# A decoder layer on one core: norm inputs centred by TensorE, squares summed on ScalarE, GpSimdE work in quarters, new orders

## The diff under test

- A matrix "centre" (identity minus 1/128) is loaded. x and the gated output of the recurrence are both multiplied by it and summed in PSUM in the place of the GpSimdE addition and the plain transpose, Wo, bo and W2 are multiplied by it once, so the inputs of all three norms have mean zero.
- The means and variances of VectorE go; ScalarE squares each tile of 128 with a running sum, for all three norms. The norms become a multiplication by one factor per token.
- For attention units 3 and 4, TensorE adds the residual in PSUM and the VectorE addition goes.
- GpSimdE scales the primitives in quarters, splits the keys by group with a signal for each, and does it in another order.
- Three matmuls on zeros stand ahead of and among the first real ones.
- VectorE works the convolution tap by tap, with the keys taken behind the first sequence; all four orders are new, and ScalarE loads two more activation tables.

The core of the diff (the semaphores, the tiles, the later part of the orders, which is shuffled in the same manner, and the packing of the inputs are cut):

```diff
+            sp.dma_start(w[:, 2:], wpack[:, 2:]).then_inc(ld["w2"], 16)
             sp.dma_start(kvp_rows[:], kvpack).then_inc(ld["kv"], 16)
-            sp.dma_start(w[:, 2:], wpack[:, 2:]).then_inc(ld["w2"], 16)
...
-            sp.dma_start(bor[:], bo.partition_broadcast(P)).then_inc(ld["bo"], 16)
+            sp.dma_start(cen[:], centre).then_inc(ld["cen"], 16)
...
+            def warm():
+
+                pe.wait_ge(s_zero, 1)
+                mm(bank[6], zero[:], zero[:, 0:1].to_broadcast([P, 512]), start=True, stop=True)
...
             def compose_w1(k):
+                if k % QT == 0:
+                    pe.wait_ge(s_a1w, k // QT + 1)
                 if k == 0:
-                    pe.wait_ge(s_a1w, 1)
                     pe.wait_ge(s_kl, 1)
...
+            def centre_wo():
+                pe.wait_ge(ld["w2"], 16)
+                pe.wait_ge(ld["vec"], 16)
+                pe.wait_ge(ld["cen"], 16)
+                pe.wait_ge(s_vt, 1)
+                mm(DB[:, 0:D], w[:, W_O], cen[:], start=True, stop=True)
+                mm(DB[:, D:2 * D], vec[:, V_BO:V_BO + 1].to_broadcast([P, P]), cen[:], start=True,
+                   stop=True).then_inc(s_wops, 1)
+
             def turn_w2():
+
                 pe.wait_ge(s_w2t, 1)
                 for j in range(FT):
-                    last = nc.tensor.transpose(MB[:, j * P:(j + 1) * P], w2t[:, j * P:(j + 1) * P], idn[:])
+                    last = mm(MB[:, j * P:(j + 1) * P], w2t[:, j * P:(j + 1) * P], cen[:], start=True, stop=True)
                 last.then_inc(s_w2ps, 1)
 
-            def turn_r1(b):
-                pe.wait_ge(s_r1, b + 1)
+            def turn_x(b):
+
                 if b == 0:
-                    pe.wait_ge(ld["id"], 16)
+                    pe.wait_ge(ld["cen"], 16)
                     pe.wait_ge(s_kl, 1)
                 if b >= 2:
                     pe.wait_ge(s_x1n, b - 1)
                 for i in range(TPB):
-                    last = nc.tensor.transpose(bank[4 + b % 2][:, i * P:(i + 1) * P],
-                                               xc[:, b, i * P:(i + 1) * P], idn[:])
+                    mm(bank[4 + b % 2][:, i * P:(i + 1) * P], xc[:, b, i * P:(i + 1) * P], cen[:],
+                       start=(i == 0), stop=False)
+
+            def turn_hy(b):
+                pe.wait_ge(s_hy, b + 1)
+                for i in range(TPB):
+                    last = mm(bank[4 + b % 2][:, i * P:(i + 1) * P], yy[:, b, i * P:(i + 1) * P], cen[:],
+                              start=False, stop=(i == TPB - 1))
                 last.then_inc(s_r1ps, 1)
 
             def turn_ln1(b):
                 pe.wait_ge(s_x1n, b + 1)
                 if b == 0:
-                    pe.wait_ge(s_vt, 1)
+                    pe.wait_ge(ld["id"], 16)
+                    pe.wait_ge(s_wo, 1)
...
+            def residual(u):
+                b, first, n = UNITS[u]
+                pe.wait_ge(s_on, u + 1)
+                pe.wait_ge(s_x1b, b + 1)
+                t = b * TPB + first
+                mm(pair(u)[1][:, 0:n * P], idn[:], x1n[:, t:t + n].rearrange("p n d -> p (n d)"), start=True, stop=False)
+
             def project(u):
                 pe.wait_ge(s_ont, u + 1)
                 for i in range(UNITS[u][2]):
-                    last = mm(pair(u)[1][:, i * P:(i + 1) * P], onT[:, i * P:(i + 1) * P], w[:, W_O], start=True, stop=True)
+                    last = mm(pair(u)[1][:, i * P:(i + 1) * P], onT[:, i * P:(i + 1) * P], wob[:, 0],
+                              start=u not in PE_RES, stop=u not in PE_RES or i == UNITS[u][2] - 1)
                 last.then_inc(s_rps, 1)
 
...
+            warm()
+            warm()
             branch_x(0)
+            warm()
             branch_y(0)
-            branch_x(1)
             branch_y(1)
             branch_y(2)
+            keys()
+            branch_x(1)
             branch_x(2)
             branch_x(3)
-            keys()
+            values()
+            gate_a(0)
+            branch_y(3)
             gate_x(0)
-            branch_y(3)
-            gate_a(0)
-            values()
+            turn_x(0)
+            turn_x(1)
+            centre_wo()
+            compose_w1(0)
             gate_x(1)
             gate_a(1)
-            gate_a(2)
-            gate_x(2)
-            gate_a(3)
-            gate_x(3)
-            compose_w1(0)
             compose_w1(1)
             compose_w1(2)
+            gate_x(2)
+            gate_a(2)
             compose_w1(3)
             compose_w1(4)
             compose_w1(5)
             compose_w1(6)
+            gate_a(3)
+            gate_x(3)
             compose_w1(7)
             compose_w1(8)
-            turn_r1(0)
             compose_w1(9)
+            turn_hy(0)
             compose_w1(10)
             compose_w1(11)
             compose_w1(12)
             compose_w1(13)
-            turn_r1(1)
+            turn_hy(1)
+            turn_x(2)
+            turn_ln1(0)
             compose_w1(14)
             compose_w1(15)
-            turn_ln1(0)
-            compose_w2(0)
-            turn_r1(2)
             stack_q0(0)
             stack_q0(1)
             stack_q0(2)
-            stack_q0(3)
-            turn_ln1(1)
+            compose_w2(0)
             compose_w2(1)
             compose_w2(2)
+            stack_q0(3)
             scores(0, 0)
+            turn_x(3)
+            turn_ln1(1)
+            turn_hy(2)
+            scores(0, 1)
             project_q(1)
-            scores(0, 1)
-            turn_r1(3)
             compose_w2(3)
             compose_w2(4)
+            scores(1, 0)
             compose_w2(5)
-            scores(1, 0)
+            compose_w2(6)
+            turn_ln1(2)
             scores(1, 1)
-            turn_ln1(2)
-            compose_w2(6)
             compose_w2(7)
             project_q(2)
+            turn_scores(0, 0)
             compose_w2(8)
-            compose_w2(9)
             scores(2, 0)
             scores(2, 1)
-            turn_scores(0, 0)
...
+            def take_wo():
+                act.wait_ge(s_wops, 1)
+                nc.scalar.copy(wob[:].rearrange("p i d -> p (i d)"), DB[:, 0:2 * D]).then_inc(s_wo, 1)
+
+            def squares(n):
+
+                if n < B:
+                    act.wait_ge(s_r1ps, n + 1)
+                    src = [bank[4 + n % 2][:, i * P:(i + 1) * P] for i in range(TPB)]
+                else:
+                    u = n - B
+                    src = ln2_in(u)
+                    act.wait_ge(s_rps if u in PE_RES else s_r2, u + 1)
+                if n > 0:
+                    act.wait_ge(s_sq, n)
+                for i, x in enumerate(src):
+                    last = fn(junk[:, i], x, ACT.Square, accum_out=ssq[:, n, i:i + 1])
+                last.then_inc(s_sq, 1)
+
             def root_ln(n):
 
-                act.wait_ge(s_var, n + 1)
-                fn(rs[:, n % 2], mv[:, n % 2, :, 1], ACT.Ln, bias=epsc[:]).then_inc(s_lnv, 1)
+                act.wait_ge(s_const, 2)
+                act.wait_ge(s_sq, n + 1)
+                fn(rs[:, n], ssq[:, n], ACT.Ln, scale=1.0 / D, bias=epsc[:]).then_inc(s_lnv, 1)
 
             def root_exp(n):
                 act.wait_ge(s_lnv, n + 1)
-                fn(rs[:, n % 2], rs[:, n % 2], ACT.Exp, scale=-0.5).then_inc(s_rs, 1)
+                fn(rs[:, n], rs[:, n], ACT.Exp, scale=-0.5).then_inc(s_rs, 1)
 
             def ln1(b):
-                act.wait_ge(s_rstd, b + 1)
+                act.wait_ge(s_rs, b + 1)
                 for i in range(TPB):
-                    last = fn(x1n[:, b * TPB + i], bank[4 + b % 2][:, i * P:(i + 1) * P], ACT.Identity,
-                              scale=rs[:, b % 2, i:i + 1], bias=nb[:, b % 2, i:i + 1])
+                    last = fn(x1n[:, b * TPB + i], bank[4 + b % 2][:, i * P:(i + 1) * P], ACT.Copy,
+                              scale=rs[:, b, i:i + 1])
                 last.then_inc(s_x1n, 1)
 
...
             def ln2(u):
                 b, first, n = UNITS[u]
                 if u < 2:
-                    act.wait_ge(s_rstd, B + u + 1)
+                    act.wait_ge(s_rs, B + u + 1)
                 else:
                     act.wait_ge(s_rstd_late, u - 1)
-                for i in range(n):
-                    last = fn(x2n[:, b * TPB + first + i], r2[:, first + i], ACT.Identity, scale=rs[:, u % 2, i:i + 1],
-                              bias=nb[:, u % 2, i:i + 1])
+                for i, x in enumerate(ln2_in(u)):
+                    last = fn(x2n[:, b * TPB + first + i], x, ACT.Copy, scale=rs[:, B + u, i:i + 1])
                 last.then_inc(s_x2n, 1)
 
...
+            def squares3(u):
+                act.wait_ge(s_r3, u + 1)
+                if u >= 1:
+                    act.wait_ge(s_sq3, u)
+                if u >= 2:
+                    act.wait_ge(s_rstd3, u - 1)
+                for i in range(UT):
+                    last = fn(junk3[:, i], rr[:, u % 2, i], ACT.Square, accum_out=ssq3[:, u % 2, i:i + 1])
```

(217 more changed lines are left out.)

377 lines of the change are left out of this document (169 added, 208 removed).

## The computation

```python
def _layernorm(x, axis=-1, eps=1e-05):
    m = jnp.mean(x, axis=axis, keepdims=True)
    v = jnp.var(x, axis=axis, keepdims=True)
    return (x - m) / jnp.sqrt(v + eps)
...
x1 = jnp.einsum('btd,dh->bth', x, w_x) + b_x
xp = jnp.pad(x1, ((0, 0), (TW - 1, 0), (0, 0)))
x2 = sum((conv_w[i] * xp[:, i:i + T, :] for i in range(TW))) + conv_b
gate_x = sigmoid(x2 @ gi_w + gi_b);  gate_a = sigmoid(x2 @ ga_w + ga_b)
log_a = -8.0 * gate_a * softplus(a_param);  a = exp(log_a)
_, h = associative_scan(combine, (a, gate_x * x2 * sqrt(1 - exp(2 * log_a))), axis=1)
out = h * gelu(x @ w_y + b_y)
...
attn = softmax(clip((q @ k.T) * scale, -CLAMP, CLAMP));  return (attn @ v) @ Wo + bo
...
W = einsum('k,kir,kro->io', softmax(top_k logits), A_sel, B_sel)     # for W1 and for W2
h = jax.nn.gelu(x @ W1);  return h @ W2
...
x = _layernorm(x + _L0_attn_ref(x, ...), axis=-1)
x = _layernorm(x + _L0_xattn_ref(x, ctx_768, ...), axis=-1)
x = _layernorm(x + _L0_ffn_ref(x, ...), axis=-1)
```

## The kernel as it stood

| | |
|---|---|
| time, median of 2 runs | 177.38 us (176.49 to 178.27) |
| profiled execution's own time | 175.25 us |
| its span in the profile | 173.5 us |
| TensorE busy | 147.2 us (85%) |
| VectorE busy | 129.9 us (75%) |
| ScalarE busy | 110.9 us (64%) |
| GpSimdE busy | 70.1 us (40%) |

### One profiled run, no edit

One profiled execution on the slowest core, in us unless ns is written; L12 is line 12 of the kernel. 1 busy time (PEld: TensorE's weight loads), 2 busy tenths in 40 slices (PEclk: granted clock), 3 DMA queues, 4 the chain that ended last, 5 costly groups with the idle time before them and its releaser, 6 DMA issues.

```text
span 173.5 us, 2540 instructions
## 1 busy us (share of the span) xinstructions
PE 147.2 (85%) x820; PEld 94.7 (55%) x820; DVE 129.9 (75%) x291; ACT 110.9 (64%) x204; POOL 70.1 (40%) x84
## 2 busy tenths in 40 slices
PE   0999960598975999999999689989879999999970
PEld 0446510243432455676749674773766477778870
DVE  0577999999995879597988899889894046454643
ACT  2669887490445756686859776985897873545500
POOL 3006280599999925234223230222225004223422
PEclk9999995579999999999999999999999999999996
DMA  3899999960000003424412430000000001111012
GB/s 108 254 343 435 416 434 427 431 209 16 2 0 0 4 0 91 105 63 106 95 30 61 107 80 0 0 4 0 0 0 4 2 0 30 34 32 32 17 43 60
DMA packets 7512, 17.67 MB, mean 102 GB/s; under 512 B 1755, under 2 KB 4187, under 8 KB 6731
## 3 DMA queue, kind: packets, MB, share of 16 engines
q1 hardware_dynamic: 7499, 17.52, 30.1%
HBM read 12.79 MB, written 1.05 MB: 80 GB/s over the span
## 4 chain that ended last, share of the span: by engine, by line
PE 55%; POOL 12%; ACT 9%; issue 2%; DVE 1%; POOLq 0%; DVEq 0%
PE ps L508 11%; PE ps L581 8%; PE ps L565 8%; PE ps L427 7%; PE ps L528 7%; POOL ks L1584 6%; PE ps L484 4%; ACT ab L906 3%; POOL xc L1571 3%; ACT a L917 2%; PE ps L550 2%; PE ps L466 2%; ACT aa L942 2%; PE ps L470 1%; POOL vhat L1597 1%
## 5 line engine op out<-in xcount | busy, mean ns | idle before, releaser
L1609 POOL TENSOR_SCALAR ab<-ab 128x360 f32<-128x360 f32 x16 | 17.7, 1108 | 47.7 <-DVE ab L1297 47.7
L1283 DVE TENSOR_REDUCE mx<-ps 128x12 f32<-128x924 f32 (+1 forms) x32 | 24.0, 791 | 7.7 <-PE ps L484 7.6
L508 PE MATMUL ps<-idn,ab 128*128 128x128 f32 x192 | 25.4, 275 | 3.8 <-ACT ab L906 3.8
L508 PEld LDWEIGHTS ps<-idn,ab 128*128 128x128 f32 x192 | 21.5, 141 | 10.4 <-ACT ab L906 7.3
L1297 DVE SCALAR_TENSOR_TENSOR ab<-ps,mc 128x924 f32<-128x924 f32 (+1 forms) x32 | 24.0, 791 | 0.4
L417 PE MATMUL ps<-ab 128*128 128x512 f32 x32 | 16.6, 673 | 7.8 <-issue 7.8
L1584 POOL TENSOR_TENSOR ks<-kst,hm 128x308 fp32r<-128x308 f32 x16 | 15.8, 1018 | 6.3 <-DVE kst L1209 6.3
L484 PE MATMUL ps<-ks,qs 128*128 128x308 f32 (+1 forms) x80 | 16.7, 335 | 0.4 <-DVE ab L1297 0.4
L906 ACT ACTIVATE ab<-ab 128x872 f32<-128x872 f32 x16 | 14.9, 931 | 2.6 <-DVE ab L1297 2.6
L917 ACT ACTIVATE a<-ps 128x512 f32<-128x512 f32 x24 | 13.2, 598 | 4.5 <-PE ps L508 4.5
L565 PE MATMUL ps<-yy,w 128*128 128x512 f32 (+1 forms) x40 | 16.0, 516 | 0.0
(11 more groups left out here) (123 smaller groups left out, 295.6 us busy)
## 6 DMA issues: line engine op xcount, KB each, us to landing
ab<-in_b SPq DMA_DIRECT2D x2, 2048.0 KB, 15.5
a<-in_a2T SPq DMA_DIRECT2D x2, 2048.0 KB, 25.3
qs<-gx SPq DMA_DIRECT2D x24, 64.0 KB, 2.0
qs<-uu SPq DMA_DIRECT2D x24, 64.0 KB, 2.0
xc<-in_xT SPq DMA_DIRECT2D x4, 256.0 KB, 4.1
ab<-in_a1T SPq DMA_DIRECT2D x1, 1024.0 KB, 9.1
b2s<-in_b SPq DMA_DIRECT2D x1, 1024.0 KB, 14.7
out<-gx SPq DMA_DIRECT2D x8, 128.0 KB, 1.8
```

The lines of the kernel that those rows point to most:

```text
L508: last = nc.tensor.transpose(o[:, n * P:(n + 1) * P], z[:, t % NZ, lo:lo + P], idn[:])
L1283: v.tensor_reduce(heads(mx, part), score_part(part), AX_X, ALU.min).then_inc(s_top, 1)
L1609: g.tensor_scalar(zz, zz, 0.0, None, ALU.max).then_inc(s_c1, 1)
```

## A guess before measuring

The prediction took TensorE to bound the kernel; 5 + 2.5 + 1.5 + 1 - 3.0 gave 7.0 us won, from 177.4 to about 170.4 us, range 165.5 to 175.5.

## Measured

Change in run time: -3.9%.

The kernel after takes 168.39 us (median of 11 runs, 166.80 to 169.48) against 176.05 us before (10 runs, 173.57 to 178.27, measured in turn). Some executions of each kernel are slower than the rest at a lower granted clock, and the ratio compares the others alone, whose means are 168.2 and 175.1 us: 0.961, 95% interval 0.955 to 0.967, or 6.9 us.

What follows compares the result with a forecast made beforehand.

Steps and rivals of the forecast that it cites:

- the early keys: Front: keys taken after three convolution taps let TensorE compose W1 near 23 us, ending a 7.8 us wait; 5 us counted.
- the slow clock: Front: the 32 matmuls of W1 average 673 ns against 596 in W2, as the clock need not fall; 2.5 us.
- TensorE's idle time: Whole kernel: TensorE is busy for 147.2 of 173.5 us, and its idle time is what the change can win.
- GpSimdE's addition: Before the first norm: TensorE's waits for this addition are 3.4 us, of which 1.5 us were counted as won.
- TensorE's new work: Sixteen more 128-wide matmuls, the centring of Wo and two residuals: about 2.7 us of TensorE against the gain.
- The middle: Between 95 and 130 us, where TensorE idles 4.7 us: VectorE loses statistics, ScalarE gets squares; 1 us won.
- the rival: ScalarE, loaded with 20 us more, becomes the limit between 50 and 130 us: 180 us; slower by over 2% given 0.06.
- The end: At the very end two squares take the place of two statistics, 0.3 us lost.

## Looking back

### Why the time was right and its main reason wrong

**The main cause.** The change gains 6.9 us (ratio 0.961, 0.955 to 0.967) because the statistics leave VectorE and GpSimdE's additions leave the way to the first norm, in orders that use the freed time. Neither half wins alone: the new orders with the old norm arrangement took 178.52 us (ratio 1.018), the old orders with the new norms 176.76 us (1.012). Together they take 168.39. Each single part matters: with the statistics put back on VectorE alone the kernel took 174.57 us (0.998), with the additions back on GpSimdE alone 172.69 us (0.988), and with the recurrence of the last sequences put back ahead of the first scores 173.89 us (0.998).

**How the statistics cost.** VectorE takes the maximum of every tile of scores and then shifts the scores by it. Between the first and the last of these shifts it is busy for 58 of 65 us. The new orders move the last sequence's recurrence, 2.6 us of VectorE, from ahead of the first scores into that stretch. With the statistics gone it still lasts 65.2 us (65.0 before); with them back it lasts 69.0, with VectorE 4.5 us busier. That it is VectorE's time, for the most part, was shown by adding 8.7 us of work to it that nobody reads, 4.7 of them in this stretch, with the squares left on ScalarE: the stretch became 68.7 us and the kernel 172.05 us (0.986). That is 2.5 of the 3.7 points that the statistics cost, a point being a hundredth of the time before; the rest is 1.0 us behind the last shift, where the statistics of the last norms stand, and what the intervals leave.

**What the orders bring.** Putting the recurrence ahead of the first scores again moved the first shift from 60.1 to 62.8 us. That edit moved the scan of the third sequence and some of ScalarE's work as well, so the loss is not that of one recurrence alone. In the old orders the freed VectorE stood idle instead, 8.8 us in one piece just ahead of the first queries, as TensorE had them late.

**The step that failed: the early keys.** The prediction's largest term was 5 us, for TensorE's wait of 7.8 us for the keys, with 2.5 us more for the slow clock behind it. The wait did vanish, and the 32 matmuls of W1 went from 673 to 592 ns. But with this part undone alone, in the kernel after, the kernel took 169.22 us (0.967, 0.958 to 0.975), the scores began at the same 60.1 us, and the matmuls of W1 still took 592 ns. The difference, 0.6 points, is within the intervals. In place of 4.8 us of waiting for the rows of the keys there were 1.9 us, and 2.7 us for the keys themselves: the early order moves TensorE's idle time and takes none away. The rest of the 7.8 us is gone in that kernel too. VectorE ended its work on the keys 3.0 us sooner than before, as a product ahead of it took 0.69 us in place of 3.50 with GpSimdE idle beside it, and TensorE came to the wait 2.1 us later; no run takes these two apart. The early keys in the kernel before even made it slower (180.54 us, 1.031), as ScalarE's gates were held back and the recurrence with them.

**What held of it.** That TensorE's idle time is what can be won fits the front: ahead of the first shift it fell from 16.2 to 6.1 us. By the starts in the trace 4.4 us of that are filled by the matmuls on zeros, and TensorE's other work grew by 1.3 us, which leaves the 4.3 us of the front. From 31.9 us on TensorE works without a gap up to the first shift. In the old orders with the new norms TensorE waited 6.4 us for the keys and from 29.6 us on had one gap of 0.2 us until the first queries, and the chain that ended last runs through that wait, so there it did count.

**The steps that were mis-sized: GpSimdE's addition and TensorE's new work.** The addition was counted as 1.5 us. Put back alone, it cost 2.7 points: 172.69 us (0.988, 0.983 to 0.992), with 3.2 us of waits of TensorE and the first shift 2.4 us later. The centring was counted as sixteen more matmuls of 128, 2.6 us. The trace has two for each product with the centring matrix, 64 in place of 16 and 8.5 us in place of 2.6. With the matmuls on zeros and the residuals TensorE is busy for 7.8 us more, against 2.7 counted.

**The middle.** It was counted as 1 us, and that ScalarE's load would eat the rest was the rival. The middle gained nothing by itself; it took in the recurrence. ScalarE was busy for 12.4 us more in all (110.9 to 123.3), not for the 20 us and two table loads that were counted, and nothing shows it as a limit: in the chain of the kernel after that ended last it has 1%, and with the squares taken from it and the statistics on VectorE the middle grew by 3.8 us. One reason for the lower load is that a norm without a bias is cheaper: 370 ns for a tile of 128 against 457. The Trainium skill states it, in "ScalarE: Activation LUTs", What ACT_TABLE_LOAD costs: each per-partition scale or bias operand adds about 93 ns; the trace has 87 ns for the one that went. A square starts every 0.25 us, its read of the sum included.

**The end.** Squares in the place of statistics were expected to cost 0.3 us there. From the last matmul to the end of the span it is 5.0 us, against 5.3 before, and the whole stretch behind the last shift is 1.5 us shorter, 1.0 of them by the statistics.

**Why the sum held.** That was luck. The terms of 5, 2.5 and 1.5 us for the front stood for 9 us, less some of the 2.7 us of new work; the front gained 4.3 us to the first shift. The middle gave none of its 1 us, and the end gave 1.5 us where 0.3 were to be lost. The profiles show 5.6 us and the runs 6.9, against 7.0 predicted, and the 170.4 us were reckoned from a time before of 177.38 where ten runs gave 176.05.

**Open.** The undone pieces do not add up to the gain (3.7, 2.7 and 3.7 points for statistics, addition and recurrence, against 3.9 in all): that they share the same gaps is likely and not shown. For the recurrence the profile shows 2.7 us only, all ahead of the first shift, and where the rest lies is open. How the old orders would do with the squares at better places was not tried, nor the additions at another place in GpSimdE's order. Nor was the part of the warm-up matmuls, of the quarters on GpSimdE and of the residual on TensorE measured by itself.

### What to carry to other kernels

Before a wait of the busiest engine is priced, ask which wait takes its place: here an early wait for the keys' rows stood where the late wait for the keys had been. Count all of that engine's idle time up to the next stage (5.6 us in one order, 6.1 in the other), not the one wait. Moving work off an engine that is 90% busy in one stretch gains nothing until the orders put something useful in its place (1.012 in the old orders, 0.961 in the new); measure both halves apart and together. Adding work that nobody reads to one engine is a cheap way to learn whether its time or its place in the chain is what costs.

### What the runs showed of the hardware

A product of two SBUF tiles on VectorE took 3.50 us in the kernel before, beside GpSimdE's scaling of the primitives, and 0.68 us in the kernel after at 41.63 us, where GpSimdE was idle. The timeline of VectorE in the kernel before, of GpSimdE at the same time, and of VectorE in the kernel after:

```profile
23.20 3.50 DVE L1222 TENSOR_TENSOR gx<-gx,x 128x512 f32<-128x512 f32 x1
```

```profile
22.15 3.99 POOL L1566 TENSOR_TENSOR b2s<-b2s,wsel 128x2048 f32<-128x2048 f32 x1 [3.83 <-DMA b2s<-in_b]
```

```profile
41.63 0.68 DVE L1331 TENSOR_TENSOR gx<-gx,x 128x512 f32<-128x512 f32 x1
```

The long product ended at 26.70 us, 0.56 us behind GpSimdE's. "GPSIMD Engine Reference" of the Trainium skill, Key points, has the rule: the two engines share their SBUF interfaces, and a VectorE instruction with two SBUF inputs contends. The trace agrees. This product stood ahead of the keys in the kernel before, so GpSimdE had a part in the wait of 7.8 us.

In the kernel after the keys stand early in TensorE's order, and the transfer of their rows stands behind the second half of the small weights. It took 9.6 us from issue to landing, against 6.9 before, and TensorE waited 4.8 us for it. It had been busy for 0.86 of the 5 us up to 15.0, and from 12 to 18 us the granted clock was 0.50, its lower level of 1.2 GHz; the keys' matmuls took 748 ns instead of 422. The stretches around it:

```profile
10.00:15.00 5.00, 0.86 (x2) 0.69 (x3) 1.72 (x3) 1.16 (x3) 0.00 (x0) 0.70 1.06 325
15.00:20.00 5.00, 5.00 (x14) 3.24 (x12) 1.35 (x2) 0.33 (x1) 3.46 (x4) 0.62 0.98 413
```
